# Copying the transposed probabilities ahead of the next exps on ScalarE, in a two-layer graph attention kernel

## The chip, the cores and the metric

The kernel runs on one core of a Trainium2 chip. Its time is the device time of one execution in microseconds (us). Five engines of the core work side by side, each through its own list of instructions in order: TensorE (PE, matrix products into the banks of PSUM; PEld are its weight loads), VectorE (DVE), ScalarE (ACT), GpSimd (POOL) and SyncE (SP), which here starts the DMAs. They meet through semaphores: an instruction waits until a count is reached, and what stands behind it on its engine waits with it.

## The reference

The input is a batch of 32 graphs, each of 256 nodes with 384 features, and their adjacency. Two layers follow each other, each on a layer-normalised and rectified input and with a residual sum:

```
h = jnp.maximum(_layernorm(x, axis=-1), 0.0)
x = x + _L0_gnn_ref(h, Wq, bq, Wk, bk, Wv, bv, Wf, bf, adj)     # softmax attention, 6 heads of 64
h = jnp.maximum(_layernorm(x, axis=-1), 0.0)
x = x + _L1_gnn_ref(h, adj, W, b, w_src, w_dst, H_w, H_b)       # graph attention, 12 heads of 32, gated
```

The change lies in the first layer's attention:

```
scores = jnp.einsum('bhqd,bhkd->bhqk', q, k) / np.sqrt(HEAD_SIZE)
probs = jax.nn.softmax(scores + bias, axis=-1)
ctx = jnp.einsum('bhqk,bhkd->bhqd', probs, v)
```

## The kernel before

Two graphs make a pair, and 16 pairs pass through a pipeline of three stages that share one body: while pair p0 is in the first layer, p1 (the pair before it) is in the first part of the second layer and p2 in its last part. The bodies at the start and the end have fewer stages: pair 0 passes the first layer alone. The bodies between are one loop. Every engine runs the same sequence of parts, and the order within a part is written out by hand.

A body begins with ten slots of projections (Q, K and V of p0) and goes on with STEPS = 15 steps s = 0 to 14. The first layer's attention of a pair is 12 units, one for each head and graph; two units that stand side by side form a round i = 0 to 5. A round passes through these stations:

- step 2i, TensorE, `scores(i)`: the mask (L412) and the scores (L420) of both heads into two banks of PSUM. VectorE takes the negated row maxima `nmax` (L724).
- step 2i, ScalarE: four exps (L896, two for each unit) read the scores, write `probs` and add up the rows.
- step 2i + 1: VectorE's reciprocal of the sums (L732); ScalarE normalises one half of each unit (L885), VectorE the other (L735).
- step 2i + 2, TensorE, `probs_T`: eight transposes (L434) back into the round's two banks. ScalarE copies the banks to `probsT` (L917), one copy for a unit.
- step 2i + 3, TensorE, `context(i)`: eight products of `probsT` with V (L451).

So in an even step s ScalarE has the exps of round s/2 and the copies of round s/2 - 1. TensorE issues in that step first the scores of round s/2; then, in the steps 0 to 5, projections of the second layer (`h` in steps 0 and 1, the gate in 2 to 5), in step 4 also the transpose of the second layer's maxima (L511) and a product with them (L526), which waits for VectorE's `top_diag` (L740); and then the transposes of round s/2 - 1.

The second layer's pair gives the engines other work in the same steps: ScalarE the factors of the exponentials (L920 to L922, step 4), tanh of the gates (L881), and the casts to `X` (L932 and L926, steps 5 to 12), VectorE the factors `G` (L778 to L781) and, from step 9 on, the neighbour masks `Mp` (L603), GpSimd the rest `X` (L1032). TensorE gathers with `Mp` and `X` (L388, L398) from step 10 on, and at the end of a body multiplies with Wf.

Of the kernel before, what the change touches and what calls it, by code (L numbers as in the profile page):

```python
# [30 lines left out]
ACT = mybir.ActivationFunctionType  # L31
# [26 lines left out]
HEADS2 = UNITS // 2  # L58
# [38 lines left out]
def due(p, k):  # L97

    return not isinstance(p, int) or p > 0 or (p == 0 and k > 0)
# [55 lines left out]
def graph_layers(nc, x, adj, adjT, Wq, Wk, Wv, Wf, W1, HwT, bq, bk, bv, bf, gb, w_src, w_dst, Hb, out):  # L155
# [5 lines left out]
    def sb(name, shape, dt=F32):  # L161
        return nc.alloc_sbuf_tensor(name, shape, dt)
# [23 lines left out]
    probsT = sb("probsT", [P, 4, 2, NODES])  # L186
# [42 lines left out]
    def sig(name, per):  # L229
        return Signal(nc, name, per)  # L230
# [6 lines left out]
    use0, use1 = sig("use0", USES0), sig("use1", USES1)  # L237
# [7 lines left out]
    pt_done, pv_done = sig("pt_done", UNITS), sig("pv_done", HEADS2)  # L245
# [20 lines left out]
    def bank_of(name, k):  # L266
        return bank[USES[name, k][0]]

    def norm_bank(c):

        return bank[5] if c == 2 else bank_of("E", c)

    def filled(name, k):
        return USES[name, k][1] + 1
# [542 lines left out]
    def scalar_body(act, pn, p0, p1, p2):  # L817
# [9 lines left out]
        if p0 is not None:  # L827
            for c in range(KC):
                act.wait_ge(use0.sem, use0.upto(p0, filled("A", c)))
                o = bank_of("A", c)  # L830
                nc.scalar.activation(hT_hi[:, c, :], o[:, :], ACT.Relu).then_inc(hi_done.sem, 1)  # L831
        for slot in range(SLOTS + 1):
# [22 lines left out]
            if p0 is not None and 0 <= slot - 1 < SLOTS:  # L855
                what, k = PROJECTIONS[slot - 1]
                act.wait_ge(use0.sem, use0.upto(p0, filled(what, k)))
                o = bank_of(what, k)
# [12 lines left out]
        if p1 is not None:  # L871
            for c in range(KC):
                act.wait_ge(e_filled.sem, e_filled.upto(p1, c + 1))
                o = norm_bank(c)
                nc.scalar.activation(hT_hi[:, c, :], o[:, :], ACT.Relu).then_inc(hi2_done.sem, 1)
        for s in range(STEPS):
# [5 lines left out]
            if p0 is not None and s % 2 == 1 and s < UNITS:  # L882
                act.wait_ge(rinv_done.sem, rinv_done.upto(p0, s // 2 + 1))
                for n in (s - 1, s):
                    nc.scalar.activation(probs[:, n % 4, 0, :], probs[:, n % 4, 0, :], ACT.Copy,  # L885
                                         scale=rinv[:, n % 4, 0:1]).then_inc(pn0_done.sem, 1)
            if p0 is not None and s % 2 == 0 and s < UNITS:
                for n in (s, s + 1):
                    o = bank_of("S", n)
                    act.wait_ge(max_done.sem, max_done.upto(p0, n + 1))  # L890
                    if n >= 4:
                        act.wait_ge(use0.sem, use0.upto(p0, filled("PT", n - 4)))
                    elif due(p0 - 1, 1):
                        act.wait_ge(use0.sem, use0.upto(p0 - 1, filled("PT", UNITS - 4 + n)))
                    for q in range(2):
                        nc.scalar.activation(probs[:, n % 4, q, :], o[:, q * NODES:(q + 1) * NODES], ACT.Exp,  # L896
                                             bias=nmax[:, n % 4, q:q + 1],
                                             accum_out=rsum[:, n % 4, q:q + 1]).then_inc(exp_done.sem, 1)
            for t in at(H_STEPS, s) if p1 is not None else ():
                act.wait_ge(use1.sem, use1.upto(p1, filled("h", t)))  # L900
                o = bank_of("h", t)
# [5 lines left out]
                if t == 0 and due(p1 - 1, T):  # L907
                    act.wait_ge(out_done.sem, out_done.upto(p1 - 1, T))
                nc.scalar.activation(h1[:, t, :, :].rearrange(flat), o[:, 0:H], ACT.Copy).then_inc(h1_done.sem, 1)  # L909
            for n in (s - 2, s - 1) if p0 is not None and s % 2 == 0 and 0 < s // 2 <= HEADS2 else ():  # L910
                act.wait_ge(use0.sem, use0.upto(p0, filled("PT", n)))
                o = bank_of("PT", n)
                if n >= 4:
                    act.wait_ge(pv_done.sem, pv_done.upto(p0, n // 2 - 1))
                elif due(p0 - 1, HEADS2):
                    act.wait_ge(pv_done.sem, pv_done.upto(p0 - 1, HEADS2 - 1 + n // 2))
                nc.scalar.activation(probsT[:, n % 4, :, :].rearrange("p k q -> p (k q)"), o[:, :], ACT.Copy).then_inc(pt_done.sem, 1)  # L917
            if p1 is not None and s == PREPARE + 1:
                act.wait_ge(ein_done.sem, ein_done.upto(p1, 1))
                nc.scalar.activation(e_out[:, :, 0:2, :], e_in[:, :, 0:2, :], ACT.Exp)  # L920
# [13 lines left out]
            if p1 is not None and s == S_STEP:  # L934
                act.wait_ge(use1.sem, use1.upto(p1, filled("sT", 0)))
                o = bank_of("sT", 0)
# [115 lines left out]
    with block:  # L1052
# [50 lines left out]
        @block.scalar  # L1103
        def _(act):
            scalar_body(act, 0, None, None, None)
            weights_high(0, 3)
            act.wait_ge(rows_in.sem, 16 * 8)
            act.wait_ge(consts.sem, 3)
            scalar_body(act, 1, 0, None, None)
            scalar_body(act, 2, 1, 0, None)  # L1110
            scalar_body(act, 3, 2, 1, 0)
            with act.Fori(3, PAIRS - 1) as i:
                scalar_body(act, i + 1, i, i - 1, i - 2)
            scalar_body(act, None, PAIRS - 1, PAIRS - 2, PAIRS - 3)
            scalar_body(act, None, None, PAIRS - 1, PAIRS - 2)
            scalar_body(act, None, None, None, PAIRS - 1)
# [62 lines left out]
```

## Time and profile before

| | |
|---|---|
| time, median of 3 runs | 1645.91 us (1641.17 to 1647.62) |
| the profiled execution's own time | 1647.56 us |
| its span, first to last instruction | 1645.6 us |
| mean granted clock of TensorE | 0.932 of full speed |
| TensorE busy | 1377.1 us (84%) |
| VectorE busy | 1233.9 us (75%) |
| ScalarE busy | 908.0 us (55%) |
| GpSimd busy | 726.2 us (44%) |

A busy time is the sum over an engine's instructions; matrix products overlap each other, so a busy TensorE is not TensorE at its peak. In the views an instruction is named by its line, its engine, its operation, what it writes and reads, and a count. A timeline gives start and duration in us, and in square brackets how long the engine had been idle before it and which instruction ended the idle time. The granted clock is a share of TensorE's full 2.4 GHz.

### The profile page before, as it was taken

To read this page: it belongs to the slowest core of one execution; us is meant where nothing else is said; L and a number is where in the kernel's file an instruction comes from. 1 tells how busy PE (TensorE), PEld (TensorE's weight loads), DVE (VectorE), ACT (ScalarE), POOL (GpSimd) and SP (SyncE) were. 2 spreads that over 40 slices of the span, in tenths; PEclk is the share of its full clock that TensorE was granted. 3 is DMA by queue.
4 is the path that set the end of the run, shared out by engine and by line. 5 is a ranking of instruction groups with operands and counts; after the bars stand their busy time and mean duration, and the time that the engine had idled before them with its cause. 6 is when DMAs were issued, how large, how long until landed. Compare 5 with 4: busy or idle time off the path is not lost.

```text
span 1645.6 us, 34964 instructions
## 1 busy us (share of the span) xinstructions
PE 1377.1 (84%) x11872; PEld 1104.0 (67%) x11920; DVE 1233.9 (75%) x3048; ACT 908.0 (55%) x2183; POOL 726.2 (44%) x799
## 2 busy tenths in 40 slices
PE   5688988979898897979979797997979889797654
PEld 4375866758577675857768585775858677585553
DVE  3237877878688787778878777887877788677877
ACT  4457374664737566373755637465573746547241
POOL 4024543635344363444536344453534445344454
PEclk9799998999899998999999899999989999799877
DMA  5000000101001010100101000010100001000000
GB/s 154 1 26 2 23 23 2 46 1 34 11 2 43 0 45 0 32 13 0 45 0 45 0 22 22 0 45 0 45 0 22 22 0 45 0 23 0 1 20 20
DMA packets 37645, 34.28 MB, mean 21 GB/s; under 512 B 18400, under 2 KB 37600, under 8 KB 37600
## 3 DMA queue, kind: packets, MB, share of 16 engines
q1 hardware_dynamic: 37600, 33.71, 6.8%
q8 instruction: 24, 0.39, 0.1%
q14 instruction: 21, 0.17, 0.0%
HBM read 21.12 MB, written 12.58 MB: 20 GB/s over the span
## 4 chain that ended last, share of the span: by engine, by line
issue 31%; PE 24%; POOL 18%; DVE 13%; ACT 12%; DMA 1%; POOLq 0%; SPq 0%; ACTq 0%; DVEq 0%
ACT probs L896 5%; PE bank L347 4%; PE bank L420 4%; PE bank L349 3%; PE bank L348 3%; PE bank L451 3%; DVE Mp L603 3%; POOL part L964 3%; ACT probsT L917 3%; POOL xb L999 3%; POOL hy L1019 3%; POOL h L970 2%; POOL h L993 2%; DVE nmax L724 1%; PE bank L434 1%
## 5 line engine op out<-in xcount | busy, mean ns | idle before, releaser
L603 DVE SCALAR_TENSOR_TENSOR Mp<-bank,d_neg,adj_n 128x256 bf16<-128x256 f32 x768 | 317.8, 476 | 64.8 <-PE bank L367 63.4
L896 ACT ACTIVATE probs<-bank,nmax 128x256 f32<-128x256 f32 x384 | 176.4, 473 | 167.7 <-DVE nmax L724 167.7
L1032 POOL TENSOR_TENSOR X<-G,X 128x792 bf16<-128x792 f32 x64 | 109.5, 1711 | 281.1 <-ACT X L926 280.9
L451 PE MATMUL bank<-probsT,v_sb 128*64 128x256 f32 x768 | 130.2, 469 | 114.1 <-ACT probsT L917 114.1
L724 DVE TENSOR_REDUCE nmax<-bank 128x2 f32<-128x512 f32 x192 | 123.3, 684 | 101.8 <-PE bank L420 101.7
L398 PE MATMUL bank<-X,Mp 128*128 128x66 bf16 x4608 | 189.7, 202 | 4.4 <-DVE Mp L603 4.4
L398 PEld LDWEIGHTS bank<-X,Mp 128*128 128x128 bf16 x4608 | 181.7, 103 | 12.2 <-DVE Mp L603 4.7
L451 PEld LDWEIGHTS bank<-probsT,v_sb 128*64 128x64 f32 x768 | 55.8, 160 | 152.5 <-ACT probsT L917 86.6
L964 POOL TENSOR_TENSOR part<-part 128x198 f32<-128x198 f32 x128 | 75.5, 612 | 168.0 <-DVE part L624 168.0
L367 PE MATMUL bank<-sT,sel 128*128 128x256 bf16 x384 | 80.9, 295 | 63.0 <-DVE Mp L603 56.6
L420 PE MATMUL bank<-kT,qT 64*128 64x256 f32 x768 | 121.7, 440 | 0.0
L1026 POOL TENSOR_TENSOR G<-h,e_leak 128x384 f32<-128x384 f32 x64 | 59.6, 942 | 133.3 <-ACT e_leak L922 127.9
L970 POOL TENSOR_TENSOR h<-h,gb_b 128x384 f32<-128x384 f32 x64 | 69.8, 1110 | 98.0 <-DVE h L636 98.0
L860 ACT ACTIVATE qT<-bank,bq_c 128x512 f32<-128x512 f32 x48 | 33.0, 687 | 143.1 <-PE bank L349 143.1
L420 PEld LDWEIGHTS bank<-kT,qT 64*128 64x128 f32 x768 | 73.6, 207 | 55.1 <-issue 48.9
L434 PE MATMUL bank<-ident,probs 128*128 128x128 f32 x768 | 107.9, 285 | 2.0 <-ACT probs L885 2.0
L993 POOL TENSOR_TENSOR h<-h,hr 128x384 f32<-128x384 f32 x64 | 71.2, 1130 | 85.0 <-DVE h L643 85.0
L917 ACT ACTIVATE probsT<-bank 128x512 f32<-128x512 f32 x192 | 104.6, 606 | 4.2 <-PE bank L434 3.8
L434 PEld LDWEIGHTS bank<-ident,probs 128*128 128x128 f32 x768 | 87.7, 146 | 23.4 <-issue 20.0
L367 PEld LDWEIGHTS bank<-sT,sel 128*128 128x128 bf16 x384 | 24.4, 101 | 113.7 <-DVE Mp L603 68.3
L831 ACT ACTIVATE hT_hi<-bank 128x512 fp32r<-128x512 f32 x48 | 25.2, 597 | 128.7 <-PE bank L465 128.7
L347 PE MATMUL bank<-W_hi,hT_hi 128*128 128x384 f32 x192 | 70.5, 367 | 28.4 <-ACT h L909 19.1
(149 smaller groups left out, 3975.4 us busy)
## 6 DMA issues: line engine op xcount, KB each, us to landing
x_sb<-in_x SPq DMA_DIRECT2D x16, 768.0 KB, 4.7
out<-hy SPq DMA_DIRECT2D x32, 384.0 KB, 2.4
adj_u<-in_adj SPq DMA_DIRECT2D x16, 128.0 KB, 4.5
adjT_u<-in_adjT SPq DMA_DIRECT2D x16, 128.0 KB, 2.4
y<-in_Wq SPq DMA_DIRECT2D x1, 576.0 KB, 5.9
hr<-in_Wk SPq DMA_DIRECT2D x1, 576.0 KB, 10.2
hy<-in_Wv SPq DMA_DIRECT2D x1, 576.0 KB, 9.9
gl<-in_Wf SPq DMA_DIRECT2D x1, 576.0 KB, 10.8
```

Of the source, the lines that this page charges most:

```text
L347: nc.tensor.matmul(o, stat_hi, mov_hi, start=c == 0, stop=False, skip_group_check=True)
L367: last = nc.tensor.matmul(o[:, k * NODES:(k + 1) * NODES], sel[:, head + k, :], sT[:, g * NODES:(g + 1) * NODES], start=True, stop=True)
L398: last = nc.tensor.matmul(o, Mp[:, n % 2, k, j, seg(i)], X[:, 2 * g + j, part, :, head + k, :], start=False, stop=False, skip_group_check= ...
L420: last = nc.tensor.matmul(o[side][:, q * NODES:(q + 1) * NODES], qT[rows, c, seg(2 * g + q)], kT[rows, c, g * NODES:(g + 1) * NODES], star ...
L434: last = nc.tensor.transpose(o[:, k * NODES + q * P:k * NODES + (q + 1) * P], probs[:, n % 4, q, seg(k)], ident[:, :])
L451: last = nc.tensor.matmul(ctx[side * HD:(side + 1) * HD, g * NODES:(g + 1) * NODES], v_sb[:, 2 * g + k, head * HD:(head + 1) * HD], probsT ...
L603: last = nc.vector.scalar_tensor_tensor(Mp[:, n % 2, k, j, :], o[:, k * NODES:(k + 1) * NODES], d_neg[:, t, head + k:head + k + 1], adj_n[ ...
L724: nc.vector.tensor_reduce(nmax[:, n % 4, :], o[:, :].rearrange("p (q k) -> p q k", q=2), AX.X, ALU.max, negate=True).then_inc(max_done.sem, 1)
L896: nc.scalar.activation(probs[:, n % 4, q, :], o[:, q * NODES:(q + 1) * NODES], ACT.Exp, bias=nmax[:, n % 4, q:q + 1], accum_out=rsum[:, n ...
L917: nc.scalar.activation(probsT[:, n % 4, :, :].rearrange("p k q -> p (k q)"), o[:, :], ACT.Copy).then_inc(pt_done.sem, 1)
L964: nc.gpsimd.tensor_tensor(part1[:, i, :, :].rearrange(flat), part1[:, i, :, :].rearrange(flat), part2[:, i, :, :].rearrange(flat), ALU.add ...
L1032: nc.gpsimd.tensor_tensor(X[:, t, 2, :, :, :].rearrange(f3), G[:, t % 2, :, :, :].rearrange(f3), X[:, t, 1, :, :, :].rearrange(f3), ALU.su ...
```

## The change

The block of ScalarE's body that copies the transposed probabilities is moved, unchanged, from behind the exps and the `h` copies of the step to a place ahead of the exps.

```
@@ scalar_body, in the loop over the steps s @@
+            for n in (s - 2, s - 1) if p0 is not None and s % 2 == 0 and 0 < s // 2 <= HEADS2 else ():
+                act.wait_ge(use0.sem, use0.upto(p0, filled("PT", n)))
+                o = bank_of("PT", n)
+                if n >= 4:
+                    act.wait_ge(pv_done.sem, pv_done.upto(p0, n // 2 - 1))
+                elif due(p0 - 1, HEADS2):
+                    act.wait_ge(pv_done.sem, pv_done.upto(p0 - 1, HEADS2 - 1 + n // 2))
+                nc.scalar.activation(probsT[:, n % 4, :, :].rearrange("p k q -> p (k q)"), o[:, :], ACT.Copy).then_inc(pt_done.sem, 1)
             if p0 is not None and s % 2 == 0 and s < UNITS:
                 for n in (s, s + 1):
...
-            for n in (s - 2, s - 1) if p0 is not None and s % 2 == 0 and 0 < s // 2 <= HEADS2 else ():
...
             if p1 is not None and s == PREPARE + 1:
```

The lines between move down by eight: in the changed kernel the exps are L904, the copies of `probsT` L894, and L917 is the `h` copy. The lists of the other engines are the same.

ScalarE in pair 0, rounds 0 to 3 of the first layer (`probs` the exps, `probsT` the copies, `hT_hi` the context's upper part). Before:

```order
L896 ACTIVATE probs,rsum<-bank,nmax 128x256 x4
L885 ACTIVATE probs<-probs,rinv 128x256 x2
L896 ACTIVATE probs,rsum<-bank,nmax 128x256 x4
L917 ACTIVATE probsT<-bank 128x512 x2
L885 ACTIVATE probs<-probs,rinv 128x256 x2
L896 ACTIVATE probs,rsum<-bank,nmax 128x256 x4
L917 ACTIVATE probsT<-bank 128x512 x2
```

And in the changed kernel:

```order
L904 ACTIVATE probs,rsum<-bank,nmax 128x256 x4
L885 ACTIVATE probs<-probs,rinv 128x256 x2
L894 ACTIVATE probsT<-bank 128x512 x2
L904 ACTIVATE probs,rsum<-bank,nmax 128x256 x4
L885 ACTIVATE probs<-probs,rinv 128x256 x2
L894 ACTIVATE probsT<-bank 128x512 x2
L904 ACTIVATE probs,rsum<-bank,nmax 128x256 x4
```

The copies of a round now follow directly on that round's normalisation, and the next round's four exps come behind them.

ScalarE in a body with a second layer beside the first, from the end of step 1 to the second layer's factors in step 4 (`hr` the rectified input, `gl` the gates, `e_out` and `e_leak` the factors). Before:

```order
L951 ACTIVATE hr<-hn 128x384 x2
L896 ACTIVATE probs,rsum<-bank,nmax 128x256 x4
L917 ACTIVATE probsT<-bank 128x512 x2
L881 ACTIVATE gl<-gl 128x384
L885 ACTIVATE probs<-probs,rinv 128x256 x2
L881 ACTIVATE gl<-gl 128x384
L896 ACTIVATE probs,rsum<-bank,nmax 128x256 x4
L917 ACTIVATE probsT<-bank 128x512 x2
L920 ACTIVATE e_out<-e_in 128x4x24
```

And in the changed kernel:

```order
L951 ACTIVATE hr<-hn 128x384 x2
L894 ACTIVATE probsT<-bank 128x512 x2
L904 ACTIVATE probs,rsum<-bank,nmax 128x256 x4
L881 ACTIVATE gl<-gl 128x384
L885 ACTIVATE probs<-probs,rinv 128x256 x2
L881 ACTIVATE gl<-gl 128x384
L894 ACTIVATE probsT<-bank 128x512 x2
L904 ACTIVATE probs,rsum<-bank,nmax 128x256 x4
L920 ACTIVATE e_out<-e_in 128x4x24
```

Two pairs of blocks have changed places; the gates, the normalisation and the factors stand where they stood.

## Rows read from the trace of the kernel before

**Rows 1.** TensorE's waits, whole span: us in total, times, longest us.

```profile
PE bank L451 <- ACT probsT L917: 114.1, 65, 2.8
```

**Rows 2.** Timeline of GpSimd, the mask instruction: start, duration, what.

```profile
180.15 1.05 POOL L981 TENSOR_SCALAR mask<-adj_u 128x1024 bf16<-128x1024 uint8 x1
...
668.84 1.05 POOL L981 TENSOR_SCALAR mask<-adj_u 128x1024 bf16<-128x1024 uint8 x1
763.29 1.04 POOL L981 TENSOR_SCALAR mask<-adj_u 128x1024 bf16<-128x1024 uint8 x1
859.08 1.04 POOL L981 TENSOR_SCALAR mask<-adj_u 128x1024 bf16<-128x1024 uint8 x1
959.01 1.05 POOL L981 TENSOR_SCALAR mask<-adj_u 128x1024 bf16<-128x1024 uint8 x1
...
1443.72 1.04 POOL L981 TENSOR_SCALAR mask<-adj_u 128x1024 bf16<-128x1024 uint8 x1
```

**Rows 3.** Busy time of each engine, then clock and DMA, 920 to 924.

```profile
920.00:924.00 4.00, 2.92 (x11) 1.28 (x14) 1.22 (x5) 3.45 (x7) 2.31 (x2) 0.51 0.00 0
```

**Rows 4.** Timeline of TensorE in the pair from 668.84: steps 2, 4, 7.

```profile
712.97 1.03 PE L434 MATMUL bank<-ident,probs 128*128 128x128 f32 x8
...
721.08 1.08 PE L434 MATMUL bank<-ident,probs 128*128 128x128 f32 x8
...
730.49 1.08 PE L451 MATMUL bank<-probsT,v_sb 128*64 128x256 f32 x8 [2.79 <-ACT probsT L917]
```

**Rows 5.** Timeline of pair 0, one round: ScalarE and TensorE.

```profile
57.79 0.47 ACT L896 ACTIVATE probs<-bank,nmax 128x256 f32<-128x256 f32 x1 [4.57 <-DVE nmax L724]
...
59.60 1.09 ACT L917 ACTIVATE probsT<-bank 128x512 f32<-128x512 f32 x2
...
60.75 1.98 PE L451 MATMUL bank<-probsT,v_sb 128*64 128x256 f32 x8 [2.69 <-ACT probsT L917]
...
66.45 0.47 ACT L896 ACTIVATE probs<-bank,nmax 128x256 f32<-128x256 f32 x1 [3.00 <-DVE nmax L724]
```

**Rows 6.** Timeline of ScalarE in the pair from 668.84: steps 2 to 8.

```profile
713.29 0.47 ACT L896 ACTIVATE probs<-bank,nmax 128x256 f32<-128x256 f32 x1
...
719.69 0.47 ACT L896 ACTIVATE probs<-bank,nmax 128x256 f32<-128x256 f32 x1 [1.88 <-DVE nmax L724]
...
721.84 1.09 ACT L917 ACTIVATE probsT<-bank 128x512 f32<-128x512 f32 x2 [0.23 <-PE bank L434]
...
727.55 0.46 ACT L896 ACTIVATE probs<-bank,nmax 128x256 f32<-128x256 f32 x1
...
729.34 1.10 ACT L917 ACTIVATE probsT<-bank 128x512 f32<-128x512 f32 x2
...
732.60 0.60 ACT L937 ACTIVATE sT<-bank 36x512 bf16<-36x512 bf16 x1
733.94 0.47 ACT L896 ACTIVATE probs<-bank,nmax 128x256 f32<-128x256 f32 x1 [0.74 <-DVE nmax L724]
```

**Rows 7.** Timeline of VectorE in the pair from 668.84: steps 3, 4, 9.

```profile
715.25 0.18 DVE L732 RECIPROCAL rinv<-rsum 128x4 f32<-128x4 f32 x1 [0.15 <-ACT probs L896]
...
718.96 1.29 DVE L724 TENSOR_REDUCE nmax<-bank 128x2 f32<-128x512 f32 x2 [0.43 <-PE bank L420]
...
735.90 0.18 DVE L732 RECIPROCAL rinv<-rsum 128x4 f32<-128x4 f32 x1 [0.51 <-ACT probs L896]
...
738.44 1.66 DVE L603 SCALAR_TENSOR_TENSOR Mp<-bank,d_neg,adj_n 128x256 bf16<-128x256 f32 x4 [1.07 <-PE bank L367]
```

**Rows 8.** Timelines of TensorE and ScalarE in the pair from 763.29: step 8.

```profile
828.91 1.09 PE L434 MATMUL bank<-ident,probs 128*128 128x128 f32 x8
...
829.74 0.47 ACT L896 ACTIVATE probs<-bank,nmax 128x256 f32<-128x256 f32 x1 [2.08 <-DVE nmax L724]
```

**Rows 9.** Timeline of VectorE in the pair from 859.08: steps 9, 10.

```profile
931.33 1.66 DVE L603 SCALAR_TENSOR_TENSOR Mp<-bank,d_neg,adj_n 128x256 bf16<-128x256 f32 x4 [1.45 <-PE bank L367]
...
934.03 1.29 DVE L724 TENSOR_REDUCE nmax<-bank 128x2 f32<-128x512 f32 x2 [1.04 <-PE bank L420]
```

More of the change, by code:

```diff
@@ L909, in scalar_body @@
                 nc.scalar.activation(h1[:, t, :, :].rearrange(flat), o[:, 0:H], ACT.Copy).then_inc(h1_done.sem, 1)
-            for n in (s - 2, s - 1) if p0 is not None and s % 2 == 0 and 0 < s // 2 <= HEADS2 else ():
[L911 to L917, printed above, removed]
             if p1 is not None and s == PREPARE + 1:
```

## The prediction

> **What bounds the kernel now.** I read the waits of TensorE first, then the timelines of ScalarE, VectorE and TensorE through one pair of graphs, and last the distance from pair to pair. The waits [rows 1] say that TensorE lost 114.1 us in 65 waits ahead of the context matmuls (L451), each time for the copy of the transposed probabilities (L917): the largest wait of the engine, and the one that the change goes for. The rest of the prediction asks how much of it lies on the path.
>
> The distance between pairs is read from the mask instruction, once per pair. Its 14 rows between the first and the last of [rows 2] give 13 distances, mean 97.20 us, and of three kinds: 94.45 (668.84 to 763.29; five like it), 95.79 (to 859.08; two), 99.93 (to 959.01; six). The pairs 1 and 15 outside these rows I count with the middle kind, so five, four and six. The kinds differ in TensorE's clock: in the long pair the granted clock at 920 to 924 is 0.51 [rows 3], which is the 1.2 GHz level, after TensorE had waited for the copies; in the short pair the context matmuls ran at full clock through the same wait (1.08 us for eight, 730.49 [rows 4]; 1.98 us where it is low [rows 5]).
>
> **The change part by part.** No instruction is added or removed. In five steps of each pair (s = 2, 4, 6, 8, 10) ScalarE does the two copies of round s/2 - 1 before, not behind, the four exps of round s/2. The copies wait for the transposes, which TensorE issues behind the scores of the new round and, in steps 2 and 4, behind projections of the second layer; the exps wait only for VectorE's maxima. So each copy pair gains at most the 1.81 us of the four exps (57.79 to 59.60 [rows 5]), and the exps lose the copies plus all the time that ScalarE now waits for the transposes. Behind the waiting copy are queued the exps, the three small exps for the second layer's factors, the gates and the X casts; VectorE's reciprocal waits for the exps, TensorE for X and the normalised probabilities.
>
> *Pair 0*, without a second layer beside it. A round takes 57.79 to 66.45, 8.66 us, in a closed chain: exps 1.81, copies 1.15, then context, scores and maxima 5.70 at low clock [rows 5]. TensorE waits 2.69 in it. With the copies first the exps leave this chain; they run beside the context matmuls. At low clock the wait falls to about 1.3 (an estimate: the second copy, half of the 1.09 of both, has to follow its transposes): 1.4 saved a round, over four rounds 5.6, less 1.3 by which the first exps start later: -4. If the shorter waits keep the clock up, TensorE's 5.70 - 0.72 (maxima) shrink by about half, 2.5, and a round falls by about 4: four rounds less 1.3 make -14 or so. Since TensorE would then be busy most of a round, I take -10, near the fast end.
>
> *Pairs 1 to 15*, replayed in the short pair (668.84 to 763.29):
>
> Step 2. The transposes start at 712.97 [rows 4]; a copy starts 0.76 behind its transposes' start (721.08 to 721.84 [rows 4, 6]), so at 713.73, and the two take about 1.0 (1.09 by their row, of which the next instruction overlaps some 0.1). The exps then start at 714.7, not 713.29 [rows 6]: 1.4 late. TensorE's context gets its copies earlier, but nothing behind it was waiting.
>
> Step 3 and 4. VectorE's reciprocal (715.25) waits for these exps, and its queue from there to the next maxima (718.96) has 0.43 idle [rows 7]: the maxima are 1.4 - 0.43 = 1.0 late, then VectorE's `top_diag`, the product on TensorE that waits for it, and behind that in TensorE's list the transposes (721.08 to 722.1), the copies (722.8), and behind them the exps of step 4: 723.8, not 719.69 [rows 6]. That is 4.1 late, since ScalarE, having been ahead, now stands before transposes that wait for the second layer.
>
> Step 6. Everything behind those exps is 2.8 late (they end at 725.6, where the next work began at 722.8, behind the copies). The slot in which the exps began at 727.55 comes at 730.35 and is now the copies': 1.0 later than 729.34 [rows 6]. So context 730.49 [rows 4] comes 1.0 late, not 1.8 early: TensorE's longest wait, 2.79, stays.
>
> Step 8. From 727.55 ScalarE worked without a gap to the end of sT, 732.60 + 0.60 [rows 6], 5.65 us. The same work from 730.35 ends at 736.0; the copies follow, and the exps start at 737.0 instead of 733.94 [rows 6]: 3.1 late. VectorE's reciprocal (735.90) is as late; ahead of the neighbour masks (738.44) it had 1.07 idle [rows 7], which is used up: the masks are 2.0 late. From there VectorE has hardly a gap and leads TensorE to the end of the pair, so the short pair pays +2.0.
>
> In the middle kind TensorE's context of step 7 runs at low clock, so the exps of step 8 wait for it: transposes 828.91, exps 829.74 [rows 8]. Afterwards transposes at 829.9, copies 830.7, exps 831.7: 1.95 late, less the same 1.07 of idle: +0.9. In the long kind VectorE had 1.45 idle ahead of the masks and 1.04 ahead of the next maxima [rows 9], 2.49 in all, against exps between 1.95 and 3.1 late, as in the other two kinds: between -0.5 and +0.6, taken as 0.
>
> Sum: 5 x 2.0 + 4 x 0.9 + 6 x 0 = +13.6; pair 0 -10; together +3.6. In the profiled execution's own time, 1647.56 (its span 1645.6 and 1.96 around it), that is 1651.2. That execution lay 1.65 above the median of 1645.91; against the median the forecast is 1649.5.
>
> **Rivals.**
> *Faster by the clock.* The wait of TensorE in step 9 does shrink: in the replay the copies of step 8 come 0.7 to 1.8 behind its transposes. So TensorE has one long idle stretch a pair less. For it: the long pair differs from the short one by 5.5 us, nearly all low clock. Against it: the wait of step 7, ahead of which the clock falls, stays. If every pair came out like the short one, 94.45 + 2.0 = 96.45 against a mean over the 15 of 97.0, that is -8.3; with -10 of pair 0 the time is 1628. The Trainium skill (TensorE: Matmul & The Clock Gate, What's actually happening) has it that throttled is the default state and activity releases it. By that rule this rival's shorter idle time would be worth more than my sum grants; the trace agrees as far as [rows 3] go, a low clock behind an idle stretch, but the short pair's full clock behind an equal wait [rows 4] does not follow from the length of one wait.
>
> *Slower by ScalarE's queue.* The 2.49 of idle in the long pairs is used too, because the exps of step 8 are later than 2.5; then all 15 pairs pay 2.0, +30, and with -10 the time is 1666. It decides from the point where those exps, not TensorE's scores, release the masks in every pair. For it: ScalarE has no gap from step 6 to step 8 in the replay. Against it: at low clock VectorE waits for TensorE anyway.
>
> *The wait simply goes.* If every copy came 1.81 earlier, the length of the exps, the 65 waits would all but vanish (65 x 1.81 = 118 against 114.1), and the time could fall to 1532. The Trainium skill (Perfetto Trace Analysis, Optimization Strategy) advises to take the gaps of the most-contended engine and let what blocks them start sooner. By that rule TensorE's gap would be the gain; the replay of step 6 speaks against it, since the copies don't start sooner there. I give it little.
>
> **How the numbers follow.** Forecast 0.42 (its own range 1638 to 1658: pair 0 between -4 and -14, half a microsecond a pair either way); faster by the clock 0.27; slower by the queue 0.28; the wait goes 0.03. A change under 0.5%, 8.2 us, can't be told from none by a measurement. So faster than 1637.7: 0.29; within: 0.42; slower than 1654.1: 0.29. The range takes in both near rivals: 1627 to 1668.
>
> **What would show it.** In the profile after: in pair 0 rounds of 5 to 7 us with the exps behind the copies; in the later pairs a new idle time of ScalarE ahead of the copies of step 4 (about 4 us), the exps of step 4 some 4 us later against the scores, the 2.8 us wait of TensorE in step 7 still there and that of step 9 under 1.8; distances of pairs near 96.4, 96.7 and 99.9. It is wrong if step 7's wait goes, if the shares of the three kinds change, or if VectorE has idle time left ahead of the masks.

## The result and the profile after

The changed kernel takes 1682.74 us (median of 4 runs, 1681.08 to 1684.58) against 1643.54 (4 runs of the kernel before on the same chip, 1639.22 to 1647.62). The ratio is 1.0239, 95% interval 1.0206 to 1.0272: slower, and 15 us above the top of the predicted range. The head of its page, with each engine's busy time, share and instructions:

```profile
span 1682.3 us, 35012 instructions
PE 1400.8 (83%) x11920; PEld 1114.7 (66%) x11920; DVE 1274.9 (76%) x3048; ACT 911.3 (54%) x2183; POOL 737.3 (44%) x799
```

The span grew by 36.7 us. The masks of GpSimd say where (start, duration, what):

```profile
68.35 1.04 POOL L981 TENSOR_SCALAR mask<-adj_u 128x1024 bf16<-128x1024 uint8 x1 [30.16 <-issue]
170.58 1.05 POOL L981 TENSOR_SCALAR mask<-adj_u 128x1024 bf16<-128x1024 uint8 x1
...
772.75 1.05 POOL L981 TENSOR_SCALAR mask<-adj_u 128x1024 bf16<-128x1024 uint8 x1
873.86 1.05 POOL L981 TENSOR_SCALAR mask<-adj_u 128x1024 bf16<-128x1024 uint8 x1
974.10 1.05 POOL L981 TENSOR_SCALAR mask<-adj_u 128x1024 bf16<-128x1024 uint8 x1
...
1477.99 1.05 POOL L981 TENSOR_SCALAR mask<-adj_u 128x1024 bf16<-128x1024 uint8 x1
```

The first row stood at 81.67 before: pair 0 gave 13.3 us. From 170.58 on, the 13 distances have the mean 100.57, where [rows 2] gave 97.20: 3.37 us lost in each pair. The three kinds are gone. But for the first, 99.08, all distances are near 100.2 or 101.2 (772.75 to 873.86, 873.86 to 974.10), longer than the long kind before. The waits of the engines over the span (us in total, times, longest):

```profile
DVE rinv L732 <- ACT probs L904: 149.3, 81, 2.6
...
ACT X L932 <- DVE G L781: 81.8, 62, 1.9
PE bank L367 <- DVE Mp L603: 81.2, 63, 5.1
...
PE bank L451 <- ACT probsT L894: 75.3, 34, 3.1
ACT probsT L894 <- PE bank L434: 72.0, 34, 4.2
```

The wait that the change goes for did shrink, from 114.1 in 65 [rows 1] to 75.3 in 34. Others grew: VectorE's reciprocal for the exps from 42.5, TensorE for VectorE's `Mp` from 56.6, and ScalarE for VectorE's G (L781), a wait on which the prediction had no word, from 37.5.

ScalarE in the pair whose mask is at 772.75. To compare with the short pair before, take 103.94 from each start (then the first exps of both pairs coincide):

```profile
817.63 1.09 ACT L894 ACTIVATE probsT<-bank 128x512 f32<-128x512 f32 x2 [0.37 <-PE bank L434]
818.60 0.48 ACT L904 ACTIVATE probs<-bank,nmax 128x256 f32<-128x256 f32 x1
...
826.65 1.09 ACT L894 ACTIVATE probsT<-bank 128x512 f32<-128x512 f32 x2 [4.22 <-PE bank L434]
827.62 0.48 ACT L904 ACTIVATE probs<-bank,nmax 128x256 f32<-128x256 f32 x1
...
834.22 1.07 ACT L894 ACTIVATE probsT<-bank 128x512 f32<-128x512 f32 x2
...
840.14 0.86 ACT L932 ACTIVATE X<-G 128x792 bf16<-128x792 f32 x1 [1.48 <-DVE G L781]
...
842.35 0.47 ACT L904 ACTIVATE probs<-bank,nmax 128x256 f32<-128x256 f32 x1
```

Up to the copies at 834.22 (730.28 in the short pair's time, predicted 730.35) each row is where the replay put it. Then, at 840.14, ScalarE stands 1.48 us for G. VectorE's rows show what it waits for:

```profile
838.37 1.67 DVE L780 COPY G<-e_out 128x12 f32<-128x12 f32 x1
839.94 0.17 DVE L781 COPY G<-e_leak 128x12 f32<-128x12 f32 x1
...
845.51 1.67 DVE L780 COPY G<-e_out 128x12 f32<-128x12 f32 x1
...
847.17 1.65 DVE L603 SCALAR_TENSOR_TENSOR Mp<-bank,d_neg,adj_n 128x256 bf16<-128x256 f32 x4
...
854.24 1.68 DVE L780 COPY G<-e_out 128x12 f32<-128x12 f32 x1
```

A copy of 12 numbers a partition takes 1.67 us; the one of the same shape behind it takes 0.17. GpSimd in the same time:

```profile
837.95 2.05 POOL L1032 TENSOR_TENSOR X<-G,X 128x792 bf16<-128x792 f32 x1 [5.63 <-ACT X L926]
...
845.10 2.04 POOL L1032 TENSOR_TENSOR X<-G,X 128x792 bf16<-128x792 f32 x1 [4.10 <-ACT X L926]
```

GpSimd's X runs from 837.95 to 840.00, VectorE's copy from 838.37 to 840.04; the second pair of rows ends at 847.14 and 847.18. The copy begins inside X and ends with it. The Trainium skill (SBUF — State Buffer, SBUF: two separate sides) describes a port pair that VectorE and GpSimd share as "an exclusive lock, not a bandwidth split", held for the whole instruction, with the other engine blocked; on VectorE's side it names operations in a 2-port mode, which a copy from fp32 to fp32 in SBUF triggers, and operations with two SBUF inputs. The rows agree.

Before, the same copy of the third tile just got through. VectorE's row of the kernel before, in the pair from 668.84:

```profile
737.11 0.18 DVE L780 COPY G<-e_out 128x12 f32<-128x12 f32 x1
```

and GpSimd's:

```profile
737.67 1.70 POOL L1032 TENSOR_TENSOR X<-G,X 128x792 bf16<-128x792 f32 x1 [3.71 <-ACT X L926]
```

The small copy was over 0.38 us before X began. X of GpSimd follows ScalarE's cast L926, VectorE's small copies follow the exps. With the copies of the transposed probabilities between exps and cast, GpSimd came about 1 us later, and VectorE was through. The change takes this distance away. Over the run, line 780 took 45.1 us before (row of the groups: us busy, mean ns of one):

```profile
L780 DVE COPY G<-e_out 128x12 f32<-128x12 f32 x64 | 45.1, 705 | 0.0
```

and after:

```profile
L780 DVE COPY G<-e_out 128x12 f32<-128x12 f32 x64 | 89.9, 1405 | 0.0
```

Of the four tiles of a mixed pair the copy takes 0.8 us for the first and 1.67 for the fourth in both kernels; for the second and third it takes 0.17 before and 1.67 after. The first stands beside another operation of GpSimd, line 1026, which ends at 832.32 in this pair of the changed kernel, the copy at 832.36.

### The profile page after: what moved, and what is told of

It reads as the page before. It is cut to its first block, busy times and chain, and to the rows that moved or that the text cites. A ratio compares the mean times of both kernels' runs of the same rounds, so it can differ in the third digit from the quotient of the medians.

```text
span 1682.3 us, 35012 instructions
## 1 busy us (share of the span) xinstructions
PE 1400.8 (83%) x11920; PEld 1114.7 (66%) x11920; DVE 1274.9 (76%) x3048; ACT 911.3 (54%) x2183; POOL 737.3 (44%) x799
## 4 chain that ended last, share of the span: by engine, by line
issue 30%; DVE 20%; PE 17%; POOL 16%; ACT 15%; ACTq 1%; DMA 1%; POOLq 0%; SPq 0%; DVEq 0%
ACT probs L904 8%; PE bank L347 3%; DVE Mp L603 3%; POOL part L964 3%; PE bank L348 3%; PE bank L349 3%; POOL xb L999 3%; POOL hy L1019 3%; DVE G L780 2%; POOL h L970 2%; ACT probsT L894 2%; PE bank L420 2%; DVE nmax L724 1%; POOL X L1032 1%; DVE hT_lo L713 1%
## 5 line engine op out<-in xcount | busy, mean ns | idle before, releaser
L1032 POOL TENSOR_TENSOR X<-G,X 128x792 bf16<-128x792 f32 x64 | 120.1, 1877 | 274.1 <-ACT X L926 274.0
L904 ACT ACTIVATE probs<-bank,nmax 128x256 f32<-128x256 f32 x384 | 177.4, 486 | 70.2 <-DVE nmax L724 70.2
L398 PE MATMUL bank<-X,Mp 128*128 128x66 bf16 x4608 | 193.9, 204 | 3.0 <-DVE Mp L603 3.0
L398 PEld LDWEIGHTS bank<-X,Mp 128*128 128x128 bf16 x4608 | 186.8, 105 | 11.7 <-issue 3.9
L451 PE MATMUL bank<-probsT,v_sb 128*64 128x256 f32 x768 | 124.0, 450 | 77.4 <-ACT probsT L894 75.3
L367 PE MATMUL bank<-sT,sel 128*128 128x256 bf16 x384 | 84.9, 308 | 87.1 <-DVE Mp L603 81.2
L894 ACT ACTIVATE probsT<-bank 128x512 f32<-128x512 f32 x192 | 103.3, 591 | 72.0 <-PE bank L434 72.0
L732 DVE RECIPROCAL rinv<-rsum 128x4 f32<-128x4 f32 x96 | 17.0, 177 | 149.3 <-ACT probs L904 149.3
L388 PE MATMUL bank<-X,adj_p 128*128 128x198 bf16 x768 | 96.2, 287 | 10.4 <-DVE part L624 10.4
```

The lines of the kernel that those rows point to most:

```text
L367: last = nc.tensor.matmul(o[:, k * NODES:(k + 1) * NODES], sel[:, head + k, :], sT[:, g * NODES:(g + 1) * NODES], start=True, stop=True)
L398: last = nc.tensor.matmul(o, Mp[:, n % 2, k, j, seg(i)], X[:, 2 * g + j, part, :, head + k, :], start=False, stop=False, skip_group_check= ...
L451: last = nc.tensor.matmul(ctx[side * HD:(side + 1) * HD, g * NODES:(g + 1) * NODES], v_sb[:, 2 * g + k, head * HD:(head + 1) * HD], probsT ...
L1032: nc.gpsimd.tensor_tensor(X[:, t, 2, :, :, :].rearrange(f3), G[:, t % 2, :, :, :].rearrange(f3), X[:, t, 1, :, :, :].rearrange(f3), ALU.su ...
```

## The experiments

Three theories. Theory 1: the loss is the held copies. Theory 2: it is TensorE's lower clock, and the copies are neighbours. Theory 3: it is the early steps, 2 and 4, where ScalarE now stands before transposes. "Ahead" and "behind" below speak of the copies of the transposed probabilities against the exps; each time is a median against the kernel before in the same set of runs.

**The changed kernel with the small copies as reductions over one element** (same values, other instruction):

```diff
-nc.vector.tensor_copy(G[:, t % 2, 0, :, OD:E1], e_out[:, t, 2, :].unsqueeze(2))
-nc.vector.tensor_copy(G[:, t % 2, 1, :, OD:E1], e_leak[:, t, :].unsqueeze(2)).then_inc(g1_done.sem, 1)
+nc.vector.tensor_reduce(G[:, t % 2, 0, :, OD], e_out[:, t, 2, :].unsqueeze(2), AX.X, ALU.max)
+nc.vector.tensor_reduce(G[:, t % 2, 1, :, OD], e_leak[:, t, :].unsqueeze(2), AX.X, ALU.max).then_inc(g1_done.sem, 1)
```

> The changed kernel, with VectorE's two small copies into the tile G (lines 780 and 781) written as reductions over one element, which give the same values. Theory 1 (held copies): in the changed kernel three of the four copies of line 780 in a pair take 1.67 us, each ending with GpSimd's X of line 1032, against one or two before, and they stand on the way from TensorE's X0 over the exps to the masks; a reduction is not held, so line 780 falls to about 0.2 us each, the distance of two masks goes from 100.6 to about 97, and the time to 1637 to 1645 us. Theory 2 (the clock): the pairs are longer because TensorE waits in other places and its granted clock is lower; the copies are only neighbours of that, and the time stays within 10 us of 1682. Theory 3 (early exps): the exps of steps 2 and 4 are late behind the copies and that delay is carried through; the time stays above 1665.

Measured: 1611.49 us, ratio to before 0.9786 (0.9768 to 0.9804), pairs of 95.49 us. VectorE in the pair from 740.81:

```profile
805.73 0.17 DVE L780 TENSOR_REDUCE G<-e_out 128x12 f32<-128x12 f32 x1
805.80 0.17 DVE L781 TENSOR_REDUCE G<-e_leak 128x12 f32<-128x12 f32 x1
```

and GpSimd there:

```profile
805.31 2.06 POOL L1032 TENSOR_TENSOR X<-G,X 128x792 bf16<-128x792 f32 x1 [4.98 <-ACT X L926]
```

The reduction runs in 0.17 us in the middle of GpSimd's X. So the form of the instruction decides, not its data or its place. The time is now below that of the kernel before, 71 us less than with the copies, more than theory 1 had said, since it had counted only the two holds that are new. Set against each other from the first exps (809.19 and 777.25), the cast X0 (L932) comes later by 0.69 us for the first tile (23.27 against 22.58), 2.20 for the second (840.14 less 809.19 is 30.95, against 28.75), 3.71 for the third and 5.01 for the fourth. The steps 0.69, 1.51, 1.51 and 1.30 are the four holds, each passed on; the pairs differ by 100.57 - 95.49 = 5.08.

**The kernel before with the same reductions.** The edit is the one above.

> The kernel before, with the same two copies written as reductions. Theory 1: the copies of line 780 held in the kernel before (one of 1.67 and one of 0.8 us in a pair, 45.1 us over the run) fall to about 0.2 us each; of the 32 us that goes, what lies on the path goes from the time: 1613 to 1640 us. Theories 2 and 3: the copies are neighbours and the time stays within 8 us of 1643.

Measured: 1623.98 us, 0.9856 (0.9826 to 0.9886), as theory 1 had it. The pairs are 95.37 to 95.97 us, mean 95.59: the three kinds go with the holds. Against this kernel the change in its mixed pairs is worth 95.49 - 95.59 = -0.10, nothing; of the 12.5 us between the two kernels 10.3 stand at the mask of pair 1 (70.51 against 80.76).

**Copies ahead in pair 0 alone:**

```diff
+for n in (s - 2, s - 1) if (p1 is None) and p0 is not None and s % 2 == 0 and 0 < s // 2 <= HEADS2 else ():
...
-for n in (s - 2, s - 1) if p0 is not None and s % 2 == 0 and 0 < s // 2 <= HEADS2 else ():
+for n in (s - 2, s - 1) if not (p1 is None) and p0 is not None and s % 2 == 0 and 0 < s // 2 <= HEADS2 else ():
...
```

> Copies ahead of the exps only in pair 0, where no second layer runs beside the first; in the other pairs behind them as before. All theories: pair 0 loses the 13.3 us that the mask of the next pair moved forward in the changed kernel (81.67 to 68.35 us), the other pairs keep their three kinds of distance (94.45, 95.79, 99.93) though perhaps in other numbers: 1628 to 1636 us. If the kinds are drawn anew by where the first pair ends, the sum of the other distances changes by up to 15 us either way.

Measured: 1633.77 us, 0.9923 (0.9903 to 0.9942), 13.9 us under its 1647.66; the mask of pair 1 starts at 68.89, not 81.67, and the later pairs keep their three kinds. As expected.

**Copies ahead only in the late steps of the mixed pairs.** The same edit with the condition `p1 is not None and s >= 6`; it takes step 10 too.

> Copies ahead of the exps only in steps 6 and 8 of the pairs with a second layer beside; pair 0 and steps 2 and 4 as before. Theory 1: the order of steps 6 and 8 is what moves line 780 under GpSimd's X; the copies of line 780 stay at three held in a pair and the time is 1650 to 1690 us. Theory 3: without the early exps being late the order costs nothing, and the transposes of steps 6 and 8 come earlier: 1625 to 1645 us. Theory 2: any change of TensorE's waits may lower the clock; no number.

Measured: 1646.92 us, 0.9992 (0.9980 to 1.0005); line 780 at 89.9 us, pairs of 96.85. Theory 1 was right on the holds; the time lies between the ranges, 3 us under theory 1's and 2 us over theory 3's. If a hold costs what it cost in the first run, the late order must bring something that the holds take back; the next runs ask for it.

**Copies ahead only in steps 2 and 4 of the mixed pairs.** Condition `p1 is not None and s <= 4`.

> Copies ahead of the exps only in steps 2 and 4 of the pairs with a second layer beside; pair 0 and steps 6 and 8 as before. The order of steps 6 and 8 alone held line 780 as often as the whole change does (89.9 us over the run) and yet stayed within 0.2% of the kernel before. Theory 1 (held copies are the whole loss): with the order of steps 6 and 8 as before, line 780 is held as in the kernel before (near 45 us over the run) and the time is within 8 us of 1647. Theory 3 (the early exps): steps 2 and 4 carry the loss by themselves, about 3.4 us in each of 14 pairs: 1680 to 1697 us, with line 780 held as before. If both are needed for the loss (exps later by the early steps, and copies held by the late ones), the time lies between, 1655 to 1675.

Measured: 1685.74 us, 1.0258 (1.0224 to 1.0293), pairs of 99.81, line 780 at 45.1 us as before. The early steps lose as much as the whole change, with no hold more than before. Theory 1 alone is refuted by this run, as theory 3 alone is by the first.

**Late steps and pair 0 ahead, with reductions.** Condition `p1 is None or s >= 6`, and the reductions.

> Copies ahead of the exps in pair 0 and in steps 6 and 8 of the other pairs, behind them in steps 2 and 4, and lines 780 and 781 as reductions that are not held. Theory 1: against the kernel with the whole change and the reductions (1611.5 us, pairs of 95.5 us) only the order of steps 2 and 4 differs; freed of the held copies, the order of steps 6 and 8 is worth what it gained beside three held copies (pairs of 96.85 us in place of 97.20 with 2.8 us more held), so pairs of 93.5 to 95 us and 1585 to 1605 us. Theory 3: the early order costs 1 to 3 us a pair in either case, with the same result. If the order in a mixed pair is neutral in all its steps once the copies are free, 1609 to 1614 us.

Measured: 1562.25 us, 0.9492 (0.9474 to 0.9510), pairs of 92.09 us: better than each expectation, and the fastest kernel of all. TensorE's waits ahead of the context for copies behind and ahead of the exps:

```profile
PE bank L451 <- ACT probsT L894: 27.9, 19, 1.7
...
PE bank L451 <- ACT probsT L925: 9.5, 14, 0.7
```

Together 37.4 us, of 114.1 [rows 1]; another 13.7 us ahead of the context are now a wait for VectorE's `hT_lo` (L661). ScalarE in steps 4 and 6:

```profile
767.67 0.47 ACT L904 ACTIVATE probs<-bank,nmax 128x256 f32<-128x256 f32 x1 [1.89 <-DVE nmax L724]
...
774.96 1.08 ACT L894 ACTIVATE probsT<-bank 128x512 f32<-128x512 f32 x2
```

From the exps of step 4 to the copies of step 6 it is 7.29 us, where the kernel before took 729.34 - 719.69 = 9.65 [rows 6]. Here the copies do come earlier by more than the exps' 1.81.

**Early steps ahead, with reductions.** Condition `p1 is not None and s <= 4`.

> Copies ahead of the exps only in steps 2 and 4 of the pairs with a second layer beside, with lines 780 and 781 as reductions. This completes the table of early order, late order and held copies. If the early order costs the same whatever the rest (95.49 less 92.09, 3.4 us in a pair, beside the late order with free copies; 2.6 beside neither), the pairs go from 95.59 to 98.2 to 99.0 us and the time to 1660 to 1672 us. If its cost comes only together with the late order or with held copies, the pairs stay within 1 us of 95.59 and the time within 15 us of 1624.

Measured: 1674.57 us, 1.0192 (1.0164 to 1.0221), pairs of 98.98 us; the time is 3 us above the range, the pairs are in it. This closes the table of mean distances between masks (13 of each trace, us):

| copies ahead in mixed pairs | L780, L781 copies | reductions |
|---|---|---|
| nowhere | 97.20 | 95.59 |
| steps 2 and 4 | 99.81 | 98.98 |
| steps 6 to 10 | 96.85 | 92.09 |
| all | 100.57 | 95.49 |

With reductions the two halves of the change simply add: +3.39 for the early steps (+3.40 beside the late ones), -3.50 for the late ones. With copies the late steps bring -0.35 (or +0.76), since they put two more tiles under GpSimd's X.

**Step 2 and step 4 apart, on the fastest kernel.** Conditions `p1 is None or s == 2 or s >= 6`, then `p1 is None or s == 4 or s >= 6`, both with reductions.

> The fastest kernel so far (copies ahead in pair 0 and from step 6 on, reductions, 1562 us), with the copies of step 2 ahead as well; step 4 keeps them behind. Theory 3a: the loss is step 4's, where ScalarE stands 4.2 us at the copies before it may start exps whose maxima are ready; step 2 alone makes its exps 1.3 us late, and VectorE's maxima and the next scores were what step 4 waited for (1.89 us idle there): 1562 to 1572 us. Theory 3b: the loss is step 2's: its late exps make the transposes of step 4 late: 1590 to 1612 us.

> The same kernel (1562 us) with the copies of step 4 ahead and those of step 2 behind. Theory 3a: the exps of step 4 wait for the transposes of step 2's heads, some 3 us with step 2's exps on time: pairs of 94 to 95.5 us, 1590 to 1612 us. Theory 3b: within 10 us of 1562.

Measured: 1575.49 us, 0.9578 (0.9551 to 0.9604), pairs of 93.04, with step 2; 1607.52, 0.9774 (0.9747 to 0.9800), 95.56, with step 4. So step 4 alone costs 3.47 a pair and step 2 alone 0.95; the two together cost 3.40 (the table), so these do not add, and step 4 has nearly all of it. Step 2's time lies 3.5 us above what theory 3a gave it. In the second kernel ScalarE stands at step 4's copies with its exps behind them:

```profile
794.25 1.09 ACT L894 ACTIVATE probsT<-bank 128x512 f32<-128x512 f32 x2 [4.04 <-PE bank L434]
795.22 0.48 ACT L904 ACTIVATE probs<-bank,nmax 128x256 f32<-128x256 f32 x1
```

Those exps start 17.57 us behind the pair's first (777.65), against 14.44 in the fastest kernel (767.67 less 753.23). By step 6's cast X0 1.85 of the 3.13 is left (799.41 and 773.14). The remaining 1.6 us or so of 3.47 come later, where there is a part for theory 2: from the start of line 388 to the end of the second group of line 398 behind it the second kernel takes 4.28 us (825.04 to 829.32), the fastest 2.91 (798.49 to 801.40), with the same operations. The rows are plainest in another kernel with step 4 ahead. TensorE at the end of a pair with the whole change and reductions:

```profile
825.09 2.11 PE L388 MATMUL bank<-X,adj_p 128*128 128x198 bf16 x12 [2.00 <-DVE part L624]
826.98 1.57 PE L398 MATMUL bank<-X,Mp 128*128 128x66 bf16 x24
```

Each engine's busy time there, and the granted clock (the number ahead of the last two):

```profile
824.00:828.00 4.00, 2.92 (x30) 2.76 (x31) 2.68 (x9) 3.81 (x6) 3.62 (x4) 0.65 0.00 0
```

and the same instructions in the fastest kernel:

```profile
798.49 1.19 PE L388 MATMUL bank<-X,adj_p 128*128 128x198 bf16 x12 [2.02 <-DVE part L624]
799.51 0.92 PE L398 MATMUL bank<-X,Mp 128*128 128x66 bf16 x24
```

Behind an idle time of about 2 us in both, the two groups take 3.46 and 1.94 us from the first start to the last end, 1.52 apart; the granted clock is 0.65 in the one and 1.00 in the other (797 to 801). These two pairs differ by 4.2 (60.26 and 56.07 from first exps to the next pair's `hT_hi`): 2.59 stand there at the last cast and 1.6 come behind it, nearly all in these rows. So in these two pairs over half of what the early order costs is exps that are late, and the rest is time at the lower clock. Why the clock falls in one and not in the other was not separated from the waits by a run of its own.

**Which forms are held.** The changed kernel with lines 780 and 781 as `tensor_scalar(dst, src, 0.0, None, ALU.add)`, then as `tensor_tensor(dst, src, src, ALU.max)`.

> The changed kernel, with lines 780 and 781 written as an addition of 0.0 (a tensor_scalar operation on the same tiles, the same values). This asks which form is held beside GpSimd's X. If every form from fp32 in SBUF to fp32 in SBUF with one input is held, line 780 stays near 90 us and the time within 8 us of 1682; if only the plain copy is, line 780 falls to about 11 us and the time is 1609 to 1616, as with the reductions.

> The changed kernel, with lines 780 and 781 written as the maximum of the source with itself (a tensor_tensor operation, two inputs in SBUF, the same values). By the Trainium skill, page SBUF — State Buffer, section SBUF: two separate sides, an operation of VectorE with two inputs in SBUF stands against a GpSimd operation that reads SBUF; by that the time would stay within 8 us of 1682. By the rows: line 778, a tensor_tensor of the same loop, takes 0.55 us with or without the change, but GpSimd's X does not run beside it. If this form is free, line 780 falls to about 11 us and the time is 1609 to 1616; if it is held, line 780 stays near 90 us and the time near 1682.

Measured: 1683.34 us, 1.0236 (1.0213 to 1.0260), and 1685.02, 1.0236 (1.0218 to 1.0254). The group of line 780 as tensor_scalar:

```profile
L780 DVE TENSOR_SCALAR G<-e_out 128x12 f32<-128x12 f32 x64 | 89.8, 1404 | 0.0
```

and as tensor_tensor:

```profile
L780 DVE TENSOR_TENSOR G<-e_out 128x12 f32<-128x12 f32 x64 | 90.0, 1406 | 0.0
```

Both are held just like the copy. Of the four forms tried only the reduction is free (10.7 us). One statement of the second expectation does not hold: line 778 does run beside GpSimd's X. In this kernel it stands at 838.85 for 0.55 us and X's row begins at 838.91 and is 2.04 us long, where X behind line 778 took 1.70 (737.67, the kernel before). So GpSimd loses time in these meetings too.

**How much one hold costs.** The changed kernel with reductions for the second and third tile, first for line 780 alone:

```diff
+if t in (1, 2):
+    nc.vector.tensor_reduce(G[:, t % 2, 0, :, OD], e_out[:, t, 2, :].unsqueeze(2), AX.X, ALU.max)
+else:
     nc.vector.tensor_copy(G[:, t % 2, 0, :, OD:E1], e_out[:, t, 2, :].unsqueeze(2))
```

> The changed kernel with line 780 a reduction for two of the four tiles of a pair (the second and third, each held 1.67 us), a copy for the first (0.80) and fourth (1.67). Theory 1: each held copy is passed on to the masks one for one, as the stages of the two traces show (0.69, 1.51, 1.51 and 1.3 us later from tile to tile): two times 1.5 in 15 pairs go, 45 us, 1633 to 1645 us. If the loss came by the clock instead (13.4 us of a pair at the lower clock in the changed kernel, 3.7 with all four free), it need not go by halves: below 1625 or above 1660 us.

Measured: 1667.35 us, 1.0142 (1.0116 to 1.0169), pairs of 99.53: a miss for theory 1, and within what was set for the clock (above 1660). But VectorE's rows show why (L783 and L784 are the two copies here):

```profile
830.92 0.17 DVE L781 TENSOR_REDUCE G<-e_out 128x12 f32<-128x12 f32 x1
830.99 1.59 DVE L784 COPY G<-e_leak 128x12 f32<-128x12 f32 x1
```

The reduction is free, and the copy behind it is held in its stead. With both lines as reductions for these two tiles:

> The changed kernel with both small copies (lines 780 and 781) as reductions for the second and third tile of a pair, copies for the first and fourth. In the run before it only line 780 was a reduction for these tiles, and the copy of line 781 behind it was held in its stead (54.8 us in all, against 10.6). Theory 1: with neither copy left under GpSimd's X, two times 1.5 us in 15 pairs go: pairs of 97.3 to 98.0 us, 1635 to 1648 us. If the loss came by TensorE's clock: it need not go by halves, and the pairs are below 96.5 or above 99 us.

Measured: 1632.12 us, 0.9935 (0.9910 to 0.9960), pairs of 97.22: 3.35 less than the changed kernel's 100.57, for two holds of 1.5; the pairs lie 0.08 and the time 3 us under theory 1's range. The half goes with half of the holds. But the time at the lower clock, worked out in the next section, goes by about half with them: 13.4 us a pair in the changed kernel, about 8 here, 3.7 with all four free. So the halves alone do not tell the two apart. Two pairs of this run keep 13.6 or 13.7 us at the lower clock; they take 98.17 and 98.41 us, where the changed kernel's pairs with as much take 100.2 to 101.2. Some 2.4 of the 3.35 are thus there at an unchanged clock. With the steps of X0 in the first run, that makes the holds the main price; how the remaining 0.9 divides was not taken apart.

## Why the prediction was wrong

The sum was +3.6: pair 0 -10, the mixed pairs +13.6. Between the two profiled executions it is +36.7: pair 0 -13.3, the mixed pairs +50.0.

*Pair 0* was right in mechanism and direction, and inside its bounds of -4 and -14. The fast end was nearer than the value taken. TensorE of the changed kernel in pair 0:

```profile
60.99 1.08 PE L451 MATMUL bank<-probsT,v_sb 128*64 128x256 f32 x8 [1.07 <-DVE hT_lo L661]
65.44 1.08 PE L451 MATMUL bank<-probsT,v_sb 128*64 128x256 f32 x8 [0.74 <-ACT probsT L894]
```

These two contexts are 4.45 us apart, where a round took 8.66; the wait for the copies is 0.74, and the matmuls run at full clock: 1.08, where [rows 5] had 1.98. The other kernels with this order confirm the direction (68.89 for the mask with pair 0 alone). Some of the size is chance: the two kernels with only the early steps ahead leave pair 0's order as it was, and their mask stands at 76.33 and 76.42, not 81.67. In the first of them contexts behind the same wait of 2.7 us ran at full clock (1.08 at 59.29, where the kernel before has 1.98 at 60.75).

*Steps 2 to 6* of the replay held in the pair shown. In the short pair's time the copies of step 2 came at 713.69 (predicted 713.73), the copies of step 4 at 722.71 (722.8) and its exps at 723.68 (723.8), the copies of step 6 at 730.28 (730.35). The wait of step 7 stayed, with the low clock behind it that the short pair did not have before:

```profile
835.35 1.98 PE L451 MATMUL bank<-probsT,v_sb 128*64 128x256 f32 x8 [2.84 <-ACT probsT L894]
```

The wait of step 9 shrank from 2.78 us (736.99) to 2.09 (842.59), and so stayed above the 1.8 that the prediction gave as its limit.

*Step 8 is the step that failed*: "The same work from 730.35 ends at 736.0". It ended at 737.45 (the copies at 841.39, behind sT), because the same work is not of the same length: one small copy of VectorE, whose end ScalarE's X0 waits for, had moved under GpSimd's X. The replay shifted the rows of ScalarE, VectorE and TensorE and kept their durations; GpSimd's rows were not laid beside VectorE's. The change itself moves them together: with the copies ahead, nothing is left between the exps and the cast that releases GpSimd.

*The masks, 2.0 late*, were 4.8 late (847.17, which is 743.23, against 738.44): 1.4 through step 8, and again the next tile's hold, 1.67 at 845.51, straight ahead of `Mp` on VectorE's own queue. "From there VectorE has hardly a gap and leads TensorE" was right as far as TensorE's line 388, which starts 14.65 us behind these masks in both pairs. From there the lower clock adds a second delay, for which the replay of the short pair had no term. TensorE of the changed kernel:

```profile
861.82 2.16 PE L388 MATMUL bank<-X,adj_p 128*128 128x198 bf16 x12 [0.88 <-DVE part L624]
863.77 1.57 PE L398 MATMUL bank<-X,Mp 128*128 128x66 bf16 x24
```

and of the short pair before:

```profile
753.10 1.19 PE L388 MATMUL bank<-X,adj_p 128*128 128x198 bf16 x12 [0.20 <-DVE part L624]
754.13 0.93 PE L398 MATMUL bank<-X,Mp 128*128 128x66 bf16 x24
```

The granted clock over the two groups is 0.50 and 1.00, the two levels. From line 388 to the first product with Wf (866.43 and 755.86) it takes 4.61 and 2.76 us. So the next mask comes 6.63 late (873.86 less 103.94 is 769.92, against 763.29): 4.8 at the masks and 1.84 behind them, where the prediction had +2.0 in all.

*The kinds.* Long pairs were taken to pay 0. The kinds were drawn from the trace before as if the order would leave them; they went. Summing (1 - granted clock) over 24 equal windows a pair and doubling it, since the low level is half, gives the time at 1.2 GHz: a mean of 10.2 us in a pair before, 13.4 after, 3.7 after with reductions, 0.5 in the fastest kernel. In the kernel before, 17.1 of it belong to a long pair and 3.4 to a short one. What brings the clock down in one of these kernels and not in another, no run separates.

The rivals. *Slower by ScalarE's queue* (1666) had the sign and part of the way. But its mechanism, late exps of step 8 in every pair without anything else, is not what decided: freed of the holds, the whole order costs a mixed pair nothing (95.49 against 95.59). *Faster by the clock* did not happen in the changed kernel; low clock grew. *The wait simply goes* (1532, chance 0.03) was wrong for this kernel but not idle: with steps 2 and 4 left alone and the small copies unheld, two thirds of the wait for the copies go and the time is 1562.

So the loss is three terms to a mixed pair: +3.4 for the early steps, which the replay saw coming at step 4 and thought mostly absorbed; -3.5 for the late steps, which it did not see because the first term hid it at step 6; and +3.5 for held copies (they cost a pair 5.08 us after and 1.61 before), which it did not see at all. That these add up to the measured 3.37 follows from how they are taken, each as a difference within the table; what bears them out is that the early term is the same with and without the late steps (3.40 and 3.39). The price of the holds is not fixed: it is 4.76 with the late steps alone and 0.83 with the early ones alone.

## What to carry to other kernels

When a change moves work on one engine, lay the rows of all engines beside each other at the new times, not only those that wait for each other: two instructions with no dependency (a 0.17 us copy of VectorE, a GpSimd tensor operation) cost up to 1.5 us a meeting here, and in the changed kernel each meeting went on to the end of the pair. Look in the groups for a small operation whose mean is far above its shortest (705 and 170 ns here) before reordering anything near it; writing it in another form was worth 1.4% alone, and between the kernels written so the change is 0.8% faster (1611.49 against 1623.98), not 2.4% slower. And on an in-order queue, moving one instruction ahead is a different change at each place: it paid where its input was ready (steps 6 to 10, pair 0) and cost where the queue then stood before it (step 4, 4 us), so try the places apart.

## What the runs showed of the hardware

- VectorE's fp32 copy, tensor_scalar and tensor_tensor of 128 x 12 from SBUF to SBUF, started 0.4 us into GpSimd's tensor_tensor of 128 x 792, take 1.67 us and end with it; a tensor_reduce with the same elements takes 0.17 us beside it.
- GpSimd's X of 128 x 792 took 2.05 us where its row begins 0.05 us into VectorE's tensor_tensor of line 778 (837.90, the changed kernel) and 1.70 where it begins behind it (737.67, the kernel before).
- Freeing one of two such copies in a row moves the hold to the other (1.59 us, the kernel with line 780 alone as a reduction).
- TensorE's 12 matmuls of line 388 took 1.19 or 2.11 us behind the same 2 us of idle time, at a granted clock of 1.00 (2.4 GHz; 797 to 801 in the fastest kernel) or with a part of it at 1.2 GHz (0.65 from 824 to 828, the changed kernel with reductions).
